# Attention front stage: maxima between projections, a third PSUM room, stores on ScalarE's queue, paced operand loads

**Profiler page.** The page is one execution under the profiler, slowest core; times in us unless marked ns, Lnnn a source line. Parts: engine busy times, 40 slices in busy tenths (PEclk is TensorE's granted clock), DMA queues, the critical chain, the costliest instruction groups (busy, mean ns, idle before and its releaser), DMA issues. The chain is left out here.

```text
span 1499.1 us, 44059 instructions
## 1 busy us (share of the span) xinstructions
PE 1403.9 (94%) x18460; PEld 868.0 (58%) x18460; DVE 1077.6 (72%) x2004; ACT 850.9 (57%) x1775; POOL 257.6 (17%) x388
## 2 busy tenths in 40 slices
PE   6879999999999899999999999999987879999998
PEld 4434344444444444444444345387866779999997
DVE  2476768888888888887888886066588756767766
ACT  2325537767767677677677685865455323333332
POOL 3312021111012001110111020000045611111111
PEclk9999999999999999999999999999999589999999
DMA  8564017612413215124120000121805444554441
GB/s 235 170 120 98 2 64 121 93 27 31 48 28 56 24 28 76 28 31 48 28 77 2 4 3 2 42 84 29 316 11 187 145 169 174 192 185 177 176 174 73
DMA packets 77824, 134.08 MB, mean 89 GB/s; under 512 B 12226, under 2 KB 64443, under 8 KB 72252
## 3 DMA queue, kind: packets, MB, share of 16 engines
q1 hardware_dynamic: 72412, 121.43, 31.4%
q0 software_dynamic: 3408, 8.43, 1.6%
q10 hardware_dynamic: 1808, 1.41, 0.3%
HBM read 67.75 MB, written 23.11 MB: 61 GB/s over the span
## 5 line engine op out<-in xcount | busy, mean ns | idle before, releaser
L1758 DVE TENSOR_REDUCE part_max<-pair 128x2 f32<-128x1024 f32 (+2 forms) x576 | 647.8, 1162 | 116.2 <-PE pair L1189 56.6
L1572 ACT ACTIVATE big<-pair 128x512 f32<-128x512 f32 (+1 forms) x1120 | 565.4, 612 | 242.3 <-PE pair L1210 239.7
L1183 PE MATMUL pair<-big 128*32 128x512 bf16 (+3 forms) x5120 | 362.1, 354 | 28.6 <-DVE part_max L1758 22.8
L1210 PE MATMUL pair<-big 128*32 128x512 bf16 (+3 forms) x5120 | 345.3, 352 | 4.1 <-issue 1.8
L1232 PE MATMUL pair<-big 128*17 128x512 f32 (+3 forms) x2560 | 280.3, 528 | 2.1 <-issue 1.7
L1183 PEld LDWEIGHTS pair<-big 128*32 128x32 bf16 x5120 | 135.2, 97 | 199.9 <-DVE part_max L1758 99.7
L1210 PEld LDWEIGHTS pair<-big 128*32 128x32 bf16 x5120 | 126.7, 96 | 175.7 <-ACT big L1572 90.3
L2187 POOL TENSOR_SCALAR_AFFINE_SELECT big<-big 128x512 f32<-128x512 f32 x128 | 79.7, 635 | 474.8 <-ACT big L1572 474.8
L1468 PE MATMUL pair<-big,tok 128*128 128x128 f32 x1248 | 148.6, 278 | 10.4 <-DVE big L2071 10.4
L1585 ACT ACTIVATE std<-moments,eps_col 128x1 f32<-128x1 f32 (+1 forms) x110 | 32.5, 295 | 218.9 <-DVE moments L1796 215.3
L1468 PEld LDWEIGHTS pair<-big,tok 128*128 128x128 f32 x1248 | 147.9, 195 | 13.2 <-DVE big L2071 11.3
(11 more groups left out here) (184 smaller groups left out, 1286.2 us busy)
## 6 DMA issues: line engine op xcount, KB each, us to landing
tok<-big SPq DMA_DIRECT2D x39, 1024.0 KB
big<-in_L_ffn_w SPq DMA_DIRECT2D x16, 1024.0 KB
big<-split_dram SPq DMA_DIRECT2D x216, 64.0 KB, 4.6
split_dram<-big SPq DMA_DIRECT2D x32, 384.0 KB, 2.8
big<-split_dram SPq DMA_DIRECT2D x42, 256.0 KB, 6.3
big<-routed_dram SPq DMA_DIRECT2D x39, 129.0 KB, 2.0
tok<-in_L_attn_x SPq DMA_DIRECT2D x8, 512.0 KB, 9.2
big<-in_c_query_rows SPq DMA_DIRECT2D x8, 512.0 KB, 5.3
```

Source lines behind the costliest of these rows:

```text
L1183: mm = pe.matmul(bank[q:q + STRIPE, o:o + w], m.q_op[slot][:, step.qt, h, step.r * P + q:step.r * P + q + STRIPE], m.k_op[slot][:, h, step ...
L1210: mm = pe.matmul(m.bank[step.bank][k:k + STRIPE, n * w:(n + 1) * w], m.k_op[slot][:, h, step.kb * P + k:step.kb * P + k + STRIPE], m.q_op[ ...
L1572: act.activation(m.p_ring[:, step.place, step.heads[0]:step.heads[-1] + 1, step.at:step.at + w], m.bank[step.bank][:, 0:len(step.heads) * ...
L1758: dve.tensor_reduce(m.part_max[(step.u * QT + step.qt) % 2][:, step.r, step.heads[0]:step.heads[0] + n, step.c], banks[:, :, 0:w], X, ALU. ...
```

**Old kernel.**

- median of 3 runs: 1497.12 us (1496.23 to 1497.61)
- time of the profiled execution: 1500.89 us
- its span: 1499.1 us
- TensorE matmuls busy: 1403.9 us (94%)
- VectorE busy: 1077.6 us (72%)
- ScalarE busy: 850.9 us (57%)
- GpSimd busy: 257.6 us (17%)
- mean granted clock: 0.971

**Reference program.**

```python
# x: (2, 2048, 256); 16 heads of 16 channels
q, k, v = proj(q_w), proj(k_w), proj(v_w)
scores = jnp.einsum('bhid,bhjd->bhij', q, k) / 4.0
scores = scores - abs(i - j) * slope[h]          # ALiBi
scores = jnp.where(causal, scores, -inf)
attn = softmax(scores)
x = layernorm(x + (attn @ v) @ o_w)
```

**Change tried.**

- Projections: the turn of a batch's next tile is given out before the second pair of the present one. In the order of preference a projection now stands ahead of a chunk in the last group.
- A third room, PSUM banks 0 and 1, is used by turns, projections and chunks. Until it is given back the second pass has one bank (2). It is given back once all projections are given out, a set of maxima has been sent, and the room was last used by a chunk.
- How far VectorE's estimate may be ahead when a chunk is preferred: 1600 ns with three rooms, then 700 or 1200 ns (before: 700 ns).
- The stores of the split parts are issued by ScalarE (a `Store` step in its order) instead of SyncE, each once GpSimd's part is there, and the plan's flushing of middle parts and stores follows from TensorE's estimate too.
- The tokens of the second batch are loaded after the first batch's operands, not at the start. Operand loads of the later units wait until as many scores were given out as the plan had when it placed them.

```diff
-SCORE_BANKS, SUMS_BANK, MAX_BANKS = (0, 1, 2), 3, ((4, 5), (6, 7))
+SCORE_BANKS, SUMS_BANK, MAX_BANKS = (0, 1, 2), 3, ((4, 5), (6, 7), (0, 1))
...
     for tile in range(TILES):
-        yield "turn", tile, 0
+        if tile % TPB == 0:
+            yield "turn", tile, 0
         yield "project", tile, 0
         yield "values", tile, 0
+        if tile % TPB < TPB - 1:
+            yield "turn", tile + 1, 0
         yield "project", tile, 1
...
-        self.slots, self.last_in, self.free = [0, 1], {}, {}
+        self.slots, self.last_in, self.free = [0, 1, 2], {}, {}
...
-        self.banks, self.bank_at, self.ring_clear = list(SCORE_BANKS), {}, {}
+        self.banks, self.bank_at, self.ring_clear = [b for b in SCORE_BANKS if b not in MAX_BANKS[2]], {}, {}
...
-    def flush_middles(self, force):
-
-        while self.middles and (force or self.middles[0][1] <= self.act):
-            step, at = self.middles.pop(0)
+    def flush_middles(self, force, at=0):
+
+        self.flush_stores(at)
+        while self.middles and (force or self.middles[0][1] <= max(self.act, at)):
+            step, rested = self.middles.pop(0)
             self.steps.append(step)
-            self.act = max(self.act, at) + 520
+            self.act = max(self.act, rested) + 520
             self.pool = max(self.pool, self.act + self.LAG) + 1160
-            if step.side == 1:
-                self.stored(step)
+            self.stores.append((Store(*step), self.pool + self.LAG))
+            self.flush_stores(at)
+
+    def flush_stores(self, at):
+
+        while self.stores and self.stores[0][1] <= max(self.act, at):
+            self.store()
+
+    def store(self):
+        step, low = self.stores.pop(0)
+        self.steps.append(step)
+        self.act = max(self.act, low) + 450
+        if step.side == 1:
+            self.stored(step)
+
+    def free_part(self, n):
+
+        while self.middles and self.middles[0][0].n <= n - PARTS:
+            self.flush_middles(False, self.middles[0][1])
+        while self.stores and self.stores[0][0].n <= n - PARTS:
+            self.store()
...
     def issue(self):
...
             step = self.to_issue.pop(0)[1]
+            if isinstance(step, Operands):
+                step = step._replace(pace=self.n_score)
...
     def step(self):
         self.issue()
+        if len(self.slots) == 3 and self.n_project == len(self.projects) and self.sent_at and self.last_in[2][0] == "ring":
+            self.give_room(2)
...
-        if self.dve < self.pe + 700:
+
+        ahead = 700 if self.max_columns - self.score_columns > 0.5 * UNIT_COLUMNS else 1200
+        if len(self.slots) == 3:
+            ahead = 1600
+        if self.dve < self.pe + ahead:
             order.append("chunk")
...
-        order += ["score", "chunk", "weigh", "project", "fold"]
+        order += ["score", "project", "chunk", "weigh", "fold"]
...
+        elif isinstance(step, Store):
+            act.wait_ge(s.low, step.n + 1)
+            act.dma_start(m.split_dram[step.side, :, step.m * P:(step.m + 1) * P, step.tile * TILE:(step.tile + 1) * TILE]
+                          .rearrange("a p n -> p a n"), m.parts[step.slot][:, :, :]).then_inc(s.parts_out[step.slot], 16)
...
     sp.dma_start(m.ident[:, :], t["c_ident"]).then_inc(s.ident_in, 16)
-    for i in range(TILES):
-        sp.dma_start(m.tok[:, i * BPT:(i + 1) * BPT, 0:D],
-                     m.x_view[:, i * BPT:(i + 1) * BPT, :]).then_inc(s.x_in[i], 16)
+    for i in range(TPB):
+        load_x(sp, m, s, i)
...
     for step in plan.steps:
-        if isinstance(step, Middle):
-            sp.wait_ge(s.low, step.n + 1)
-            sp.dma_start(m.split_dram[step.side, :, step.m * P:(step.m + 1) * P, step.tile * TILE:(step.tile + 1) * TILE]
-                         .rearrange("a p n -> p a n"), m.parts[step.slot][:, :, :]).then_inc(s.parts_out[step.slot], 16)
...
-        elif isinstance(step, FirstOperands):
+        if isinstance(step, FirstOperands):
             first_operands(sp, m, s, step)
+            load_x(sp, m, s, TPB + step.tile)
...
 def load_operands(sp, m, s, step):
     u, slot = step.u, step.u % 3
+    if step.pace:
+
+        sp.wait_ge(s.scored, step.pace)
```

More of the change, by code:

```diff
@@ L80 @@
 Middle = namedtuple("Middle", "tile side m n slot")
+Store = namedtuple("Store", "tile side m n slot")
 Values = namedtuple("Values", "tile room")
@@ L86 @@
 FirstOperands = namedtuple("FirstOperands", "tile stored")
-Operands = namedtuple("Operands", "u scored stored first count")
+Operands = namedtuple("Operands", "u scored stored first count pace")
 Chunk = namedtuple("Chunk", "u qt r heads c width per_bank ring room")
@@ L154, in __init__ @@
         self.n_ring = self.n_room = self.n_pair = 0
-        self.slots, self.last_in, self.free = [0, 1], {}, {}
+        self.slots, self.last_in, self.free = [0, 1, 2], {}, {}
         self.max_columns = self.score_columns = 0
         self.exped_at, self.sent_at, self.valued_at, self.turned_at, self.operands_at = {}, {}, {}, {}, {}
-        self.to_send, self.to_weigh, self.to_divide, self.sums, self.middles = [], [], [], None, []
+        self.to_send, self.to_weigh, self.to_divide, self.sums, self.middles, self.stores = [], [], [], None, [], []
         self.turned_ring, self.divided_ring, self.sums_at = {}, {}, 0
-        self.banks, self.bank_at, self.ring_clear = list(SCORE_BANKS), {}, {}
+        self.banks, self.bank_at, self.ring_clear = [b for b in SCORE_BANKS if b not in MAX_BANKS[2]], {}, {}
         self.part, self.part_used = 0, [False] * PLACES
@@ L243, in project @@
             room = self.take_room("turn", tile)
+            self.pe += 900
+            self.flush_middles(False, self.pe)
             self.steps.append(TurnX(tile, room))
-            self.pe += 900
             self.act = max(self.act, self.pe + self.PE_LAG) + 500
@@ L250, in project @@
             room = self.take_room("values", tile)
+            self.pe += 3450
+            self.flush_middles(False, self.pe - 1500)
             self.steps.append(Values(tile, room))
-            self.pe += 3450
             self.act = max(self.act, self.pe + self.PE_LAG) + 500
@@ L261, in project @@
                 self.pe += 1720
-                self.flush_middles(False)
+                self.flush_middles(False, self.pe)
+                self.free_part(n)
                 self.steps.append(High(tile, side, m, n, n % PARTS))
@@ L268, in project @@
             self.n_pair += 1
-    def flush_middles(self, force):
-        while self.middles and (force or self.middles[0][1] <= self.act):
-            step, at = self.middles.pop(0)
+    def flush_middles(self, force, at=0):
+        self.flush_stores(at)
+        while self.middles and (force or self.middles[0][1] <= max(self.act, at)):
+            step, rested = self.middles.pop(0)
             self.steps.append(step)
-            self.act = max(self.act, at) + 520
+            self.act = max(self.act, rested) + 520
             self.pool = max(self.pool, self.act + self.LAG) + 1160
-            if step.side == 1:
-                self.stored(step)
+            self.stores.append((Store(*step), self.pool + self.LAG))
[14 more added lines that the diff above has]
+            self.store()
     def stored(self, step):
-        at = self.pool + self.STORED
+        at = self.act + self.STORED
         if step.tile < TPB and step.m == 0:
@@ L289, in load_unit @@
     def load_unit(self, u, at, every, scored, stored):
-        self.to_issue += [(at + n * every, Operands(u, scored, stored, n, 1)) for n in range(LOADS)]
+        self.to_issue += [(at + n * every, Operands(u, scored, stored, n, 1, 0)) for n in range(LOADS)]
     def issue(self):
@@ L419, in fold, with give_room @@
         self.free[room.slot] = self.fold_at = self.dve + self.LAG
-    def end_first_pass(self):
-        slot = self.slots[(self.n_room + 1) % 2]
-        self.slots = [1 - slot]
+    def give_room(self, slot):
+        self.slots.remove(slot)
         for bank in MAX_BANKS[slot]:
@@ L432, in step @@
         self.issue()
+        if len(self.slots) == 3 and self.n_project == len(self.projects) and self.sent_at and self.last_in[2][0] == "ring":
+            self.give_room(2)
         if self.n_chunk == len(self.chunks) and not self.to_send and len(self.slots) == 2:
-            self.end_first_pass()
+            self.give_room(self.slots[(self.n_room + 1) % 2])
         ready = {name: at for name, at in (("send", self.send_at()), ("divide", self.divide_at()), ("chunk", self.chunk_at()),
@@ L438, in step @@
         if not ready:
-            if self.sums or self.middles:
+            if self.sums or self.middles or self.stores:
                 self.flush_middles(True)
+                while self.stores:
+                    self.store()
                 if self.sums:
@@ L2249, in sync_front @@
                  t["c_query_rows"].bitcast(BF16)[:, 0, :, :, :]).then_inc(s.first_in[0], 16)
+    sp.wait_ge(s.pool_set, 2)
```

(14 more changed lines are left out.)

**Predicted.** The prediction took TensorE to bound attention, where the whole change acts. Savings of 12 us (20 to 110 us), 4 (140 to 240) and 1 (later) summed to 17 us, so 1480 us, range 1467 to 1496.

**Effect.** The kernel now needs 2.3% less time.

| | before | after |
|---|---|---|
| median | 1497.36 us (1496.23 to 1497.77, 4 runs) | 1464.03 us (1459.55 to 1468.65, 4 runs) |
| profiled execution, its span | 1500.89, 1499.1 us | 1459.55, 1457.8 us |
| TensorE busy | 1403.9 us | 1394.9 us |
| mean granted clock | 0.971 | 0.977 |

The ratio is 0.9769 with a 95% interval of 0.9740 to 0.9798: the median is 33.3 us lower. Of the 41.3 us between the two profiled spans, idle time of TensorE fell by (1499.1 - 1403.9) - (1457.8 - 1394.9) = 32.3 us and its busy time by 9.0 us.

The account below looks back on a forecast made before the run.

Parts of the forecast that it names:

- TensorE bounds the stage: Attention, 300 to 900 us: TensorE busy 95.9 to 98.1 us of every 100, so only idle time and clock can give.
- The early stage: Attention's start: third room and earlier turn win 12 of 19.7 us idle (20 to 110 us), 4 of 8.9 (140 to 240).
- The granted clock: From 140 to 240 us, at 0.91 to 0.94, it may give back 1 or 2 us.
- the greater VectorE lead may win 1 us: Later in attention: the greater lead may win 1 us of the 2 to 4 us TensorE is idle in each 100.
- The costs: ScalarE's 32 stores, 15 us, and one bank for scores until the third room is returned, both off the path.
- The turn given out early: Early attention: the turn one piece early, with the third room, attacks waits including the projections' 5.9 us for turned tokens.
- The part behind attention: The back half of the kernel, after attention, is untouched by the change.

**Why the gain was twice the forecast.**

The forecast was faster, 1480 us with a range of 1467 to 1496; the kernel took 1464.0 us. The direction was right, and the size was missed by half: 33.3 us instead of 17, below the low end of the range.

The main cause of the gain: TensorE, which bounds attention, stopped idling in two stages. A third PSUM room filled the early stage: idle time in the first 240 us fell from 36.0 to 23.6 us, and with two rooms again (and so without the lead of 1600 ns that goes with three) it was 38.2 us and the kernel took 1480.4 us. A longer lead for VectorE filled the steady stage: idle time from 300 to 900 us fell from 18.0 to 2.4 us, TensorE's waits for the row-maximum reduction in it from 12.6 to 0.2 us, and with the old lead alone put back they were 12.6 us again, the idle time 14.5 us, and the kernel took 1476.0 us. Much of both is kept only while the operand loads are paced, that is, wait for the scores' progress: without the pacing the kernel took 1485.9 us, and 12.1 of the 33.3 us were left. These losses of 16.3, 11.9 and 21.8 us add up to 50.0 us, more than the gain of 33.3, so they aren't shares of it. For the pacing it was measured that it is worth more when the rest is there: 21.8 us with the new order, 5.8 with the old.

Point by point:

- TensorE bounds the stage, and only idle time and clock can give. This held: of 41.3 us between the profiled spans 32.3 are idle time and 9.0 busy time.
- The early stage was to give 12 us from 20 to 110 us and 4 from 140 to 240, as a third room keeps TensorE from waiting for one still being read. Idle time fell by 10.9 us (19.7 to 8.8) and by 1.8 (8.9 to 7.1). Mechanism and size of the first were right; the second was put at twice its size. The granted clock up to 240 us rose from 0.95 to 0.97, 2% of 240 us or some 5 us of full clock at most, as an estimate (the forecast said 1 or 2).
- **The step that failed: "the greater VectorE lead may win 1 us".** The forecast had the stretches in hand that show 2 to 4 us idle in every 100, and took them for a residue. They sum to 18.0 us over 600 us, and 15.6 us of them went. The sum took 1 us for the whole stretch; even 1 us of each 100 would have been 6. The rest of the page pointed the same way: VectorE was busy for 82 to 85 us and ScalarE for 70 to 73 us of each 100, so no other engine was full, and for 12.6 of the 18.0 us TensorE waited for a reduction whose work was given out too late. The old lead put back alone brought these 12.6 us back and cost 11.9 us.
- The pacing wasn't in the sum at all. It has no duration of its own, and the forecast put it at nothing without a reason. Without it bursts of operand loads held back the fetch of TensorE's own instructions: in the changed kernel without pacing a fetch came 12.6 us after the one before instead of 4 to 9 us, and TensorE stood still for 4.0 us. Five such stops took 15.9 us. Added to the kernel before it gave 5.8 us; there only two stops of over 0.9 us followed a burst, 3.2 us together.
- The costs were called off the path: stores issued by ScalarE, and one bank for scores until the third room is returned. This held. With the stores and token loads put back as before the kernel took 1461.0 us, no slower than with them changed. In the first 240 us TensorE waited 0.8 us for exponentials. What did cost is that the filled stage has waits of its own: 4.5 us of the values' matmuls for the split of a projection and 4.1 us of the scores for sent maxima, where the kernel before had at most 0.1 us of the first and 0.2 us of the second.
- The turn given out early went with the third room in the forecast. The 5.9 us wait of the projections for the turned tokens is gone after the change, but which of the two took it away was not tried apart.
- The part behind attention was to stay as it is. It did, within what executions differ by: from the last turn of attention to the end 529.2 us against 533.7, and 530.9 to 534.0 in seven other variants of the kernel.
- The new preference of projections over maxima is worth nothing here: with the old one put back the kernel took 1463.5 us.

What stays open: in the profiled executions attention ended 25.6 us later without the pacing than with it (the medians of the kernels are 21.8 us apart). TensorE's idle time up to its end was 18.9 us more, and the five stops behind bursts make up 15.9 of that. Its busy time was 6.7 us more. The granted clock was 0.67 and 0.81 over the 8 us after the two longest stops, which is worth some 4 us by an estimate from these figures; the rest wasn't settled. Nor was the reason found why bursts as full (a DMA share of 1.07 to 1.11 over 12 us, four of them from 282 to 597 us) stopped TensorE less in the old order. There no two fetches from 240 to 880 us were more than 10.0 us apart, while the fetches ahead of the five stops were 10.8 to 13.8 us apart. And the third room, its longer lead and the early turn weren't tried apart.

**What to carry to other kernels.**

When one engine bounds a long, steady stage and no other engine in it is full, add up its idle time over the whole stage before calling it small: 3% of 600 us was the largest term. With two or three rooms between TensorE and a slower reader, the depth of the lead mattered here in the steady stage and the number of rooms in the mixed one; test them apart, since neither replaced the other. Spread bulk loads by a wait on the consumer's progress even if nobody waits for their data: a stop marked "issue" behind a full DMA stretch was the sign of a starved instruction fetch. The planner's own clock, the end of its estimates of each engine's time, foresaw the total closely (34.8 us sooner, against 33.3 measured) and one part wrongly (13.1 us for the preference of projections, against none): agreement of a model with a total says little of its parts.

**What the runs showed of the hardware.**

- TensorE's instructions come by DMA in packets of 16.4 KB, one every 4 to 9 us in this stage of the changed kernel, and share the DMA engines with the data. Without the pacing, at a DMA share of 1.06 over 12 us, one packet came 12.6 us after the last, and TensorE stood for 4.0 us in the middle of a group of matmuls. The profile names no releaser for such a stop.
- The granted clock was 0.81 over the 4 us of this stop and 0.67 over the 8 us after it, that is 1.2 instead of 2.4 GHz for a part of them, while the changed kernel had 1.00 in both. In the same unpaced kernel it was 0.81 over the 8 us after a stop of 4.87 us, and 1.00 after stops of 2.93 and 1.83 us. So the longer stops were paid for twice.
